# Two chunks' blocks of X in one set of transfers, and the next tile's rows written from the first chunk on

### What is the reference?

```python
e = jnp.stack([tbl_0[ids[:, 0]], ..., tbl_38[ids[:, 38]]], axis=1)     # (2048, 39, 16)
x0 = h = e
for W in (W0, W1):                                  # 128 outputs each
    Wr = W[:, :, 0].reshape(128, 39, h.shape[1])
    h = jnp.einsum('bfd,bqd,hfq->bhd', x0, h, Wr)
    outs.append(h)
z = jnp.sum(jnp.concatenate(outs, axis=1), axis=2)  # (2048, 256)
h = jnp.concatenate([z, dense_ctx], axis=1)
h = jnp.maximum(h @ W_top1 + b_top1, 0.0)
h = jnp.maximum(h @ W_top2 + b_top2, 0.0)
y = h @ W_top3
```

### What was edited?

One call of `load_blocks` now moves the blocks of two chunks, `p` being the pair: eight transfers with two pieces of 1,280 bytes in each partition, where there were eight for each chunk. XB has three sections in place of two; a pair takes the two sections that its two chunks have modulo 3, and the half of X1 that a chunk uses is chosen so that the two stand in the same order. In even chunks the call stands after the second load of R (`load_right(u, 1)`) instead of after the fourth part (`load_right(u, 3)`) in each chunk; it waits for the X1 of the pair's second chunk. ScalarE's copy into X1 waits for the former pair. The three writes of the next tile's rows are issued in chunks 0, 1 and 2 of a tile instead of 1, 2 and 3.

```diff
@@ -57,7 +57,7 @@
 NR = 2 * NRT
 NZ = 4
 NH = 6
-NXB = 2
+NXB = 3
 NGB = 8
 
 
@@ -191,7 +191,7 @@
         left_loaded = [[sem(f"left{s}_loaded{k}") for k in range(2)] for s in range(2)]
         left_copied = [sem(f"left{s}_copied") for s in range(2)]
         x1_filled, x1_high, x1_low = sem("x1_filled"), sem("x1_high"), sem("x1_low")
-        xb_loaded = [sem(f"xb_loaded{s}") for s in range(NXB)]
+        xb_loaded = [sem(f"xb_loaded{s}") for s in range(2)]
         right_loaded = [sem(f"right_loaded{s}") for s in range(NR)]
         z_done, zh_done, zl_done, z_used = sem("z_done"), sem("zh_done"), sem("zl_done"), sem("z_used")
         h_drained = sem("h_drained")
@@ -221,6 +221,10 @@
             u = m // J + 1
             return [u] if m % J == X1_AT and u < NU else []
 
+        def x1_place(u):
+
+            return int(u % NXB > (u ^ 1) % NXB)
+
         def place(t):
             k = CPT * t % NGB * CB
             return slice(k, k + P)
@@ -288,13 +292,16 @@
                              xq[t, OFF[k]:OFF[k] + F, c:c + COLS].unsqueeze(1).broadcast_to((F, ROT, COLS))
                              ).then_inc(right_loaded[n % NR], 16)
 
-            def load_blocks(u):
-                sp.wait_ge(x1_low, u + 1)
-                at_least(sp, g_filled, NG * (u - NXB + 1))
+            def load_blocks(p):
+
+                sp.wait_ge(x1_low, 2 * p + 2)
+                at_least(sp, g_filled, NG * (2 * p - 1))
+                places = sorted((2 * p % NXB, (2 * p + 1) % NXB))
+                two = slice(places[0], places[1] + 1, places[1] - places[0])
                 for e in range(NB):
-                    sp.dma_start(XB[D * e:D * e + D, u % NXB, e, :, :, :].rearrange("p g s f -> p (g s f)").bitcast(F32),
-                                 X1[D * e:D * e + D, u % 2, :, :, :].rearrange("p g s f -> p (g s f)").bitcast(F32)
-                                 ).then_inc(xb_loaded[u % NXB], 16)
+                    sp.dma_start(XB[D * e:D * e + D, two, e, :, :, :].rearrange("p u g s f -> p u (g s f)").bitcast(F32),
+                                 X1[D * e:D * e + D, :, :, :, :].rearrange("p u g s f -> p u (g s f)").bitcast(F32)
+                                 ).then_inc(xb_loaded[p % 2], 16)
 
             load_idx(0)
             sp.dma_start(IDT, idst).then_inc(s_ids, 16)
@@ -341,15 +348,15 @@
                 else:
                     load_left(u, 1)
                     load_right(u, 3)
-                    if u >= 2:
-                        load_blocks(u - 2)
                     load_right(u, 0)
                     load_right(u, 1)
+                    if u % 2 == 0:
+                        load_blocks(u // 2 - 1)
                     load_right(u, 2)
                 if c == 1 and t >= 1 and t + 2 < NT:
                     load_hib(t + 2)
-                if c >= 1 and t + 1 < NT:
-                    write_rows(t + 1, c - 1)
+                if c < len(WRITE) and t + 1 < NT:
+                    write_rows(t + 1, c)
                 if c == CPT - 1 and t + 1 < NT:
                     if t + 3 < NT:
                         load_idx(t + 3)
@@ -358,8 +365,7 @@
                     sp.wait_ge(off_done, NQ * NT)
                     sp.dma_start(WT1, wt1[0:2 * P, :].rearrange("(t p) m -> p t m", p=P)).then_inc(s_wt1, 16)
 
-            load_blocks(NU - 2)
-            load_blocks(NU - 1)
+            load_blocks(NU // 2 - 1)
             for c in range(NC):
                 if c < 2:
                     sp.wait_ge(left_copied[0], NU)
@@ -407,9 +413,10 @@
 
             def high_x1(u):
                 act.wait_ge(x1_filled, u + 1)
-                if u >= 2:
-                    act.wait_ge(xb_loaded[(u - 2) % NXB], 16 * NB * ((u - 2) // NXB + 1))
-                A(X1[:, u % 2, :, 0, 0:F], xt, ACT.Copy).then_inc(x1_high, 1)
+                p = u // 2 - 1
+                if p >= 0:
+                    act.wait_ge(xb_loaded[p % 2], 16 * NB * (p // 2 + 1))
+                A(X1[:, x1_place(u), :, 0, 0:F], xt, ACT.Copy).then_inc(x1_high, 1)
 
             def drain_h(u):
                 act.wait_ge(z_used, J * (u + 1))
@@ -534,7 +541,7 @@
 
             def low_x1(u):
                 dve.wait_ge(x1_high, u + 1)
-                TT(X1[:, u % 2, :, 1, 0:F], xt, X1[:, u % 2, :, 0, 0:F].bitcast(F32), ALU.subtract).then_inc(x1_low, 1)
+                TT(X1[:, x1_place(u), :, 1, 0:F], xt, X1[:, x1_place(u), :, 0, 0:F].bitcast(F32), ALU.subtract).then_inc(x1_low, 1)
 
             def low_ht(u):
                 dve.wait_ge(ht_high, u + 1)
@@ -674,7 +681,7 @@
             def inner(u, g):
                 if g == 0:
                     pe.wait_ge(ht_low, u + 1)
-                    pe.wait_ge(xb_loaded[u % NXB], 16 * NB * (u // NXB + 1))
+                    pe.wait_ge(xb_loaded[u // 2 % 2], 16 * NB * (u // 4 + 1))
                 if g == 1:
                     pe.wait_ge(x1_low, min(u + 3, NU))
                 at_least(pe, g_drained, NG * u + g - 1)
```

### What did one profiled run look like?

The page is one execution under the profiler, slowest core; times in us unless marked ns, Lnnn a source line. Parts: engine busy times, 40 slices in busy tenths (PEclk is TensorE's granted clock), DMA queues, the critical chain, the costliest instruction groups (busy, mean ns, idle before and its releaser), DMA issues.

```text
span 1016.4 us, 15138 instructions
## 1 busy us (share of the span) xinstructions
PE 799.0 (79%) x4480; PEld 672.9 (66%) x4480; DVE 689.1 (68%) x1144; ACT 556.8 (55%) x1116; POOL 483.0 (48%) x500
## 2 busy tenths in 40 slices
PE   1158688877788787878788878878788778889998
PEld 0036476766677676767677767766677667777785
DVE  4368686877678776858787666867587777677222
ACT  2046465655556655646565555656566556567444
POOL 6777777665473727373655637272736500000000
PEclk9998698899989989999898997989999989899999
DMA  6386766758475856576575747574665656352000
GB/s 218 50 153 133 137 134 144 130 127 154 107 139 129 148 134 143 128 143 130 127 149 134 146 105 147 126 150 108 149 136 131 139 129 139 99 171 63 5 5 0
DMA packets 210585, 125.50 MB, mean 123 GB/s; under 512 B 144620, under 2 KB 162644, under 8 KB 210376
## 3 DMA queue, kind: packets, MB, share of 16 engines
q1 hardware_dynamic: 194632, 120.45, 47.1%
q0 software_dynamic: 15872, 4.09, 10.1%
HBM read 106.32 MB, written 7.64 MB: 112 GB/s over the span
## 4 chain that ended last, share of the span: by engine, by line
SPq 25%; DMA 24%; PE 20%; DVE 13%; issue 11%; POOL 4%; ACT 3%; DVEq 0%; ACTq 0%
SPq L295 15%; DMA R<-xq 14%; SPq L287 7%; DVE ZL L532 7%; DMA OB<-hibd 6%; DVE Z L526 5%; POOL X L388 4%; PE gl L692 4%; PE acc L643 3%; PE acc L645 2%; PE acc L644 2%; SPq L280 2%; DMA xq<-X 2%; PE gb L683 1%; PE gb L684 1%
## 5 line engine op out<-in xcount | busy, mean ns | idle before, releaser
L388 POOL DMA_INDIRECT X<-tbl,idx x496 | 482.8, 973 | 321.3 <-DMA idx<-ids 173.8
L406 ACT ACTIVATE ZH<-Z 117x512 fp32r<-117x512 f32 x448 | 280.8, 627 | 215.4 <-DVE Z L526 214.1
L526 DVE TENSOR_TENSOR Z<-lp,R 117x512 f32<-117x512 f32 x448 | 306.9, 685 | 86.9 <-DMA R<-xq 73.3
L643 PE MATMUL acc<-ZH,W0H 117*128 117x512 f32 x448 | 232.9, 520 | 166.8 <-DVE ZL L532 165.0
L532 DVE TENSOR_TENSOR ZL<-Z,ZH 117x512 fp32r<-117x512 f32 x448 | 306.4, 684 | 6.8 <-ACT ZH L406 4.6
L643 PEld LDWEIGHTS acc<-ZH,W0H 117*128 117x128 f32 x448 | 92.8, 207 | 192.4 <-DVE ZL L532 162.4
L692 PE MATMUL gl<-G,W 128*128 128x128 f32 x1248 | 215.3, 289 | 0.0
L692 PEld LDWEIGHTS gl<-G,W 128*128 128x128 f32 x1248 | 195.0, 204 | 5.1 <-issue 1.7
L644 PE MATMUL acc<-ZL,W0H 117*128 117x512 f32 x448 | 188.3, 420 | 0.0
L645 PE MATMUL acc<-ZH,W0L 117*128 117x512 f32 x448 | 187.7, 419 | 0.0
L428 ACT ACTIVATE G<-gb 128x320 f32<-128x320 f32 x256 | 110.1, 430 | 44.2 <-PE gb L685 38.6
(11 more groups left out here) (86 smaller groups left out, 560.0 us busy)
## 6 DMA issues: line engine op xcount, KB each, us to landing
R<-xq SPq DMA_DIRECT2D x256, 234.0 KB
LEFT<-xq SPq DMA_DIRECT2D x128, 234.0 KB
XB<-X SPq DMA_DIRECT2D x512, 20.0 KB
X<-tbl,idx POOLq DMA_INDIRECT x496
xq<-X SPq DMA_DIRECT2D x32, 152.0 KB
OB<-hibd SPq DMA_DIRECT2D x16, 256.0 KB, 5.8
W<-w1t SPq DMA_DIRECT2D x1, 2496.0 KB, 9.6
xq<-X SPq DMA_DIRECT2D x16, 96.0 KB
```

The costliest lines, as they stand in the source:

```text
L388: nc.gpsimd.indirect_dma_start(out=X[:, t % 2, i * D:(i + 1) * D], out_offset=None, in_=tables[f], in_offset=bass.IndirectOffsetOnAxis(ap= ...
L406: A(ZH[0:FULL, n % NH, :], Z[0:FULL, n % NZ, :], ACT.Copy).then_inc(zh_done, 1)
L526: TT(Z[0:FULL, n % NZ, :], lp[s][0:FULL, :], R[0:FULL, k % NR, :], ALU.mult).then_inc(z_done, 1)
L643: MM(out, W0H[r, j, :], ZH[r, n % NH, :], start=(j == 0), stop=False)
```

### How long did it take before?

| | before |
|---|---|
| time, median of 3 runs | 1012.69 us |
| time of the profiled execution / its span | 1018.24 us / 1016.4 us |
| busy in the span: TensorE, VectorE, ScalarE, GpSimd | 799.0, 689.1, 556.8, 483.0 us |
| chain that ended last, by SyncE's queue | 25% of the span |
| of it the issues of L295 (blocks of X), of L287 (R) | 15%, 7% |
| chain that ended last, by transfers, TensorE, VectorE | 24%, 20%, 13% |
| bytes moved by transfers | 125.50 MB, 123 GB/s on average |

### Faster or slower?

Change in run time: -10.8%.

The changed kernel takes 901.72 us (median of 4 runs, 895.23 to 903.78) against 1010.17 us for the kernel before (median of 4, 1006.71 to 1013.08): 108.5 us less, a ratio of 0.8917 with a 95% interval of 0.8859 to 0.8974. The forecast was 915 us, in a range of 875 to 965.

A forecast was written before the change was run, and what follows sets the result against it. The prediction took SyncE's issuing queue as the bound: about 14 us per tile leave it, VectorE regains at most 7.1, so 15 tiles save 106 us and 1012.7 becomes 907; with some lost in new waits 915 us, range 875 to 965.

The forecast's parts named there:

- A transfer of twice the size costs the queue no more: SyncE's queue: a larger issue costs little more, so 16 issues of about 0.62 us fewer per tile save 10 us.
- The wait of 3.9 us per tile for the written rows: SyncE's queue at a tile's end: writing the rows a chunk earlier should take away most of 3.9 us.
- Fourteen us leave the queue: SyncE's queue: fewer issues and the rows' wait take about 14 of 53 us per tile; it stops being the limit.
- VectorE gets back at most 7.1 per tile: VectorE's waits for R, X1 and one-hot rows: at most 2.4 + 2.2 + 2.5 = 7.1 us per tile.
- the tile is 46 us: Whole tile: about 46 us instead of 53, which over 15 tiles is 106 us.
- the sum: VectorE's waits in one tile of 53 us: 2.4 for R, 2.2 for X1, 2.5 for one-hot rows, 7.1 us at most.
- at H, which was to stay: VectorE's wait for the copy of H, 4.3 us in one tile: not owned by the queue, so it stays.
- the wait for the one-hot numbers is the queue's lateness, and goes with it: VectorE's wait for the one-hot rows, 2.5 us in one tile: counted among what VectorE gets back.
- The way to slower: Blocks start at the second chunk's X1, next X1's copy waits for all: 31 x 1.5 us lost, about 1059 us; slower 0.05.

### Why was the prediction right?

**The cause.** The kernel before was paced by the time that its one transfer queue spends on issues and waits, and the change takes 16 issues of 0.59 us and a wait of 3.7 us out of each tile of 128 samples. That the issues count, and not what they move, is shown by one run: eight extra transfers of 4 bytes for each pair of chunks, needed by nobody, put the changed kernel from 901.7 us back to 1009.2, which happens to be the time of the kernel before (ratio 0.999, interval 0.9969 to 1.0012). With the blocks of a pair sent as 16 transfers at the same place, all else as in the change, it takes 1023.9 us. Third section, later place and weaker waits therefore win nothing without the halving. What the halving is worth depends on how the 16 would stand: 107.5 and 122.2 us against these two kernels, in which they go out in one row. Against the kernel before with its rows written early, where they go out in groups of eight (964.0 us), the whole part of the blocks is worth 62.3 us.

TensorE's mean granted clock rose with the change from 0.926 to 0.962 of full. It is no cause apart from the queue, since adding the 4-byte issues alone brought it back to 0.919; how much of the gain passes through it was not separated.

**A transfer of twice the size costs the queue no more: right.** The median issue of the blocks took 589 ns with 20 KB and 594 ns with 40 KB; one of 4 bytes took 546. The Trainium skill says in "DMA: Bandwidth & Descriptors", section "Anatomy of one DMA — SWDGE (gpsimd) path", that many descriptors can be emitted before the added cost shows; its table is for GpSimd's path. On SyncE's queue these traces agree for 16 against 32 pieces of 1,280 bytes. The Trainium skill, on the same page, section "Issuing engines are not separate DMA queues", calls the sequencer's time to initiate a transfer usually small beside the transfer. Small or not, here 546 to 594 ns per issue helped to set the length of a tile, so the measurement decides.

**The wait of 3.9 us per tile for the written rows would mostly go: right.** With the earlier writes alone that wait is gone and the kernel takes 964.0 us, 44.8 us less, 3.0 us for each of 15 tiles. The blocks for two chunks alone gave 71.7 us (937.1). Together they gave 108.5, not the sum of 116.5; each figure is uncertain by 4 to 6 us, so it is not shown that the two overlap.

**Fourteen us leave the queue, VectorE gets back at most 7.1 per tile, the tile is 46 us: the mechanism right, the sum in part luck.** Sixteen issues of 589 ns are 9.4 us, and the wait for the rows was 3.7 us a time between 200 and 800 us: 13.1 of the 14. But a tile there became shorter by more than 7.1: it went from 55.6 to 46.2 us, 9.4 less (from 55.6 to 47.3 up to 700 us, while both kernels still gather). And the first 200 us won nothing (76 products Z before, 75 after). Over the whole run the products spread over 875.0 us before (55.1 to 930.1) and 759.5 after (54.2 to 813.7): 54.7 and 47.5 us for each of 16 tiles, 7.2 us less. So a gain per tile that was put too low was made up for by tiles that won nothing.

**Terms of that sum were mis-sized.** From 200 to 800 us VectorE's wait for R fell by 3.0 us per tile (the sum had 2.4) and idle time before the same products, with no releaser shown, by 1.0; at X1 it got back 2.6 (2.2), at the one-hot numbers 0.9 (2.5), and 0.9 at H, which was to stay. The sum read the waits from one tile of 53 us, which is a small sample.

**That the wait for the one-hot numbers is the queue's lateness, and goes with it, was the step that failed.** It held for one part of the change only. In 600 us of the kernel before the wait is 38.7 us; with the blocks for two chunks alone it fell to 4.7; with the early write of the rows alone it rose to 64.6, since that write now goes out ahead of the transfer; with both it is 34.5. One part of the change brings back what the other takes away. With the transfer moved a chunk earlier, ahead of the write, the wait is 0.0 and the kernel takes 887.1 us; with the write moved behind it the wait is 0.2 us and the time 901.5, the stall having moved to X1 (2.3 to 45.7 us). A wait of 2.7 us per tile was worth 1 us at best.

**The way to slower was real, and outweighed.** The prediction had named that the blocks start only at the second chunk's X1 and that the next X1 waits until all have landed, and priced it at 1059 us in place of 907. With the same 16 issues for two chunks, groups of eight take 964.0 us and one group of 16, at the change's place, takes 1023.9: a loss of 59.9 us. With half the number the group is issued in 5.18 us instead of 10.33, and ScalarE's copy of X1 waits only 5.4 us in 600 for the blocks, so little of this loss is left in the changed kernel.

### What carries over to other kernels?

When one queue issues everything in order, add up its issue times and waits over one period; if they fill it, the queue's time is the resource, and fewer, larger transfers pay even if the bytes stay the same. Test it by adding issues that move nothing: they show what an issue costs without touching the data flow. Do not take a queue's remaining waits for free room (of 6.9 us per tile only 3.1 were used when 10.1 us of issues were added), and do not add up the stalls of an in-order engine as gains, since a stall that is taken away may come up at the next wait. Look also at what a write that goes out earlier now stands in front of: here it delayed the one-hot numbers.

### What did the runs show of the hardware?

- The issue of a transfer of 4 bytes held SyncE's queue 546 ns (median of 176), of 40 KB in 32 pieces 594 ns, of 20 KB in 16 pieces 589 ns.
- The issue of one and the same transfer is not of one length. The one-hot numbers (256 KB) took 525 ns (median) in the kernel before, 1358 ns in the changed one behind four loads of R in a row (525 to 1956), and 515 ns when they went out a chunk earlier behind one. The second transfer of the rows' first write (152 KB) took 4671 ns in the kernel before, 2366 ns a chunk earlier in the changed one, and 5313 ns when put behind the one-hot numbers. What lengthens it was not tried apart.
- The mean granted TensorE clock was 0.926 of full (2.4 GHz) in the kernel before, with the engine busy in 79% of the span, 0.962 in the changed one (84%), and 0.919 with the 4-byte issues added (78%). In the changed kernel's tile from 452 to 498 us it was 1.00, with the engine busy 42.3 of 46 us. The busy time went from 799.0 to 753.0 us for the same 4480 matmuls.
